# Routing and collection steps of VectorE cut into smaller pieces and placed in other slots

### What is the reference?

```python
x = x + layernorm(attention0(layernorm(x)))
x = x + layernorm(experts0(layernorm(x)))
x = x + layernorm(attention1(layernorm(x)))
x = x + layernorm(experts1(layernorm(x)))

# inside the experts of layer 1
probs = softmax(x @ gate_w.T)
top2_p, top2_i = top_k(probs, 2)
w = top2_p / maximum(top2_p.sum(-1), 1e-10)
moe_out = w[:, 0:1] * out0 + w[:, 1:2] * out1      # the two chosen experts' outputs
result = clip(x + moe_out, -100, 100)
```

### What was edited?

VectorE's `choose` (slot 5) becomes `share` (slot 2), `pick` (slot 4) and `choose` (slot 5). `place` moves from slot 7 to slot 9. The scatters, one a slot from slot 8, run one a slot from slot 9, with two in slot 15. In layer 1's sweeps the two halves of the weighted sum move from slots 11 and 13 to slots 8 and 12; clip and statistics stay in slot 13; the normalisation moves from slot 15 to slot 14, and the addition stays in slot 15. A wait at the end of a half of the sum moves to the start of the next piece. The last collection, already a line of engines, has no changed line. No operation is added or removed.

```diff
--- before.py
+++ after.py
@@ -599,15 +599,23 @@
                 v.memset(A.k_stack[0:64, :, 1, :, :].bitcast(F32), 0.0).then_inc(A.rows_set, 1)
             if slot == 3 and has(n - 2):
                 route.x_norm(n - 2, nxt)
+            if slot == 2 and has(n - 3):
+                route.share(n - 3)
+            if slot == 4 and has(n - 3):
+                route.pick(n - 3)
             if slot == 5 and has(n - 3):
                 route.choose(n - 3)
-            if slot == 7 and has(n - 3):
+            if slot == 9 and has(n - 3):
                 route.place(n - 3, cur)
             if slot == 11 and has(n - 1):
                 dve.wait_ge(A.y_rstd, now)
                 add_attention()
-            if slot in (11, 13) and has(n + 3) and layer == 1:
-                collect_sum(dve, nc, Q, W, n + 3, parts=((slot - 11) // 2,))
+            if slot in (8, 12) and has(n + 3) and layer == 1:
+                collect_sum(dve, nc, Q, W, n + 3, j=(slot - 8) // 4)
+            if slot == 13 and has(n + 3) and layer == 1:
+                collect_stats(dve, nc, Q, n + 3)
+            if slot == 14 and has(n + 3) and layer == 1:
+                collect_normalise(dve, nc, Q, n + 3)
             if slot == 15 and has(n + 3) and layer == 1:
                 collect_add(dve, nc, Q, A, n + 3)
 
@@ -692,8 +700,10 @@
             if slot == 3 and has(n - 2) and layer == 0:
                 route_gpsimd_gain(pool, nc, R, W, n - 2)
 
-            if slot >= 8 and has(n - 3):
-                scatter(pool, nc, R, W, n - 3, cur, slot - 8)
+            if slot >= 9 and has(n - 3):
+                scatter(pool, nc, R, W, n - 3, cur, slot - 9)
+            if slot == SLOTS - 1 and has(n - 3):
+                scatter(pool, nc, R, W, n - 3, cur, TOP * TT - 1)
             if slot == 13 and has(n + 3) and layer == 1:
                 collect_rstd(pool, nc, Q, W, n + 3)
 
@@ -970,7 +980,7 @@
         nc.vector.tensor_tensor(R.prob[:, :, 0:E], logits, spread(R.neg_top[:, :], 2, [P, TT, E]),
                                 ALU.add).then_inc(R.less_ready, 1)
 
-    def choose(self, b):
+    def share(self, b):
 
         dve, nc, R = self.dve, self.nc, self.R
         v, E = nc.vector, R.n
@@ -982,6 +992,12 @@
         v.reciprocal(R.sum[:, :], R.sum[:, :]).then_inc(R.choice_step, 1)
         dve.wait_ge(R.choice_step, step + 2)
         v.tensor_tensor(prob, prob, spread(R.sum[:, :], 2, [P, TT, E]), ALU.mult).then_inc(R.choice_step, 1)
+
+    def pick(self, b):
+
+        dve, nc, R = self.dve, self.nc, self.R
+        v, E = nc.vector, R.n
+        step = self.CHOICE_STEPS[R.layer] * b + 1
         dve.wait_ge(R.choice_step, step + 3)
         dve.sem_inc(R.passed, 1)
         for t in range(TT):
@@ -992,6 +1008,12 @@
         for t in range(TT):
             last = v.max_index(R.best_at[:, t, :], R.best[:, t, :], R.prob[:, t, 0:E])
         last.then_inc(R.choice_step, 1)
+
+    def choose(self, b):
+
+        dve, nc, R = self.dve, self.nc, self.R
+        v, E = nc.vector, R.n
+        step = self.CHOICE_STEPS[R.layer] * b + 1
         dve.wait_ge(R.choice_step, step + 5)
         v.tensor_copy(R.best_f[:, :, :], R.best_at[:, :, 0:TOP]).then_inc(R.choice_step, 1)
         dve.wait_ge(R.choice_step, step + 6)
@@ -1200,37 +1222,45 @@
 COLLECT_STEPS = 4
 
 
-def collect_sum(dve, nc, R, W, b, buf=0, use=None, parts=(0, 1)):
+def collect_sum(dve, nc, R, W, b, j, buf=0, use=None):
 
     v = nc.vector
     got, kept = R.got[buf], R.kept[buf]
     step = (COLLECT_STEPS + R.layer) * b
     use = b if use is None else use
-    if parts[0] == 0:
+    if j == 0:
         dve.wait_ge(R.got_loaded[buf], 16 * (use + 1))
         dve.wait_ge(R.kept_loaded[buf], 16 * (use + 1))
-    for j in parts:
-        for t in range(TT):
-            last = v.scalar_tensor_tensor(kept[:, t, :], got[:, t, j, :], R.weight[:, b * TT + t, j:j + 1],
-                                          kept[:, t, :], ALU.mult, ALU.add)
-        last.then_inc(R.got_step, 1)
-        dve.wait_ge(R.got_step, step + 1 + j)
-    if parts[-1] < TOP - 1:
-        return
+    else:
+        dve.wait_ge(R.got_step, step + j)
+    for t in range(TT):
+        last = v.scalar_tensor_tensor(kept[:, t, :], got[:, t, j, :], R.weight[:, b * TT + t, j:j + 1],
+                                      kept[:, t, :], ALU.mult, ALU.add)
+    last.then_inc(R.got_step, 1)
+
+
+def collect_stats(dve, nc, R, b, buf=0):
+
+    kept = R.kept[buf]
+    step = (COLLECT_STEPS + R.layer) * b
+    dve.wait_ge(R.got_step, step + TOP)
     if R.layer == 1:
-        v.tensor_scalar(kept[:, :, :], kept[:, :, :], 100.0, -100.0, ALU.min, ALU.max).then_inc(R.got_step, 1)
+        nc.vector.tensor_scalar(kept[:, :, :], kept[:, :, :], 100.0, -100.0, ALU.min, ALU.max).then_inc(R.got_step, 1)
         dve.wait_ge(R.got_step, step + TOP + 1)
     tiles_mean_var(dve, nc, R, lambda t: kept[:, t, :], R.got_stats, R.got_mean_var, R.got_step,
                    step + TOP + 1 + R.layer, R.got_var)
 
 
-def collect_add(dve, nc, R, A, b, buf=0):
-
-    step = (COLLECT_STEPS + R.layer) * b + 3 + R.layer
+def collect_normalise(dve, nc, R, b, buf=0):
+
     kept = lambda t: R.kept[buf][:, t, :]
     dve.wait_ge(R.got_rstd_ready, b + 1)
     tiles_normalise(nc, kept, kept, R.got_mean_var, R.got_rstd).then_inc(R.got_step, 1)
-    dve.wait_ge(R.got_step, step + 1)
+
+
+def collect_add(dve, nc, R, A, b, buf=0):
+
+    dve.wait_ge(R.got_step, (COLLECT_STEPS + R.layer) * (b + 1))
     rows = A.x[:, bass.ds(b * TT, TT), :]
     nc.vector.tensor_tensor(rows, rows, R.kept[buf][:, :, :], ALU.add).then_inc(R.x_collected, 1)
 
```

### What did one profiled run look like?

One profiled execution on the slowest core, in us unless ns is written; L12 is line 12 of the kernel. 1 busy time (PEld: TensorE's weight loads), 2 busy tenths in 40 slices (PEclk: granted clock), 3 DMA queues, 4 the chain that ended last, 5 costly groups with the idle time before them and its releaser, 6 DMA issues. The chain is left out here.

```text
span 2639.6 us, 62820 instructions
## 1 busy us (share of the span) xinstructions
PE 2090.8 (79%) x17788; PEld 1338.7 (51%) x17788; DVE 1752.2 (66%) x5211; ACT 1459.1 (55%) x3386; POOL 1088.8 (41%) x1245
## 2 busy tenths in 40 slices
PE   2799999898999965999818998888888898269940
PEld 1355545554555535999704554544444554157730
DVE  3677777777777733555448878787877875335558
ACT  0366666665666641777503565655655556246644
POOL 1112434433444355777622123333333332456665
PEclk9899999999999975999958999999999999579975
DMA  6233223332223231222333433443333420323345
GB/s 151 58 97 81 71 71 94 88 99 72 71 83 90 53 97 43 69 68 69 72 96 92 105 91 94 108 110 96 87 91 102 113 78 23 107 74 88 87 131 174
DMA packets 212522, 233.89 MB, mean 89 GB/s; under 512 B 30572, under 2 KB 191916, under 8 KB 204012
## 3 DMA queue, kind: packets, MB, share of 16 engines
q1 hardware_dynamic: 192236, 193.55, 28.2%
q0 software_dynamic: 17792, 36.76, 4.4%
q10 hardware_dynamic: 2240, 0.44, 0.1%
HBM read 127.98 MB, written 103.72 MB: 88 GB/s over the span
## 5 line engine op out<-in xcount | busy, mean ns | idle before, releaser
L493 DVE TENSOR_REDUCE neg_max<-m_ps 128x1 f32<-128x384 f32 (+3 forms) x1408 | 861.5, 638 | 334.3 <-PE m_ps L218 321.4
L377 ACT ACTIVATE probs<-s_ps 128x1024 f32<-128x1024 f32 (+3 forms) x1024 | 693.3, 702 | 434.9 <-PE s_ps L180 426.8
L218 PE MATMUL m_ps<-k_stack,q_stack 128*128 128x128 bf16 (+3 forms) x2048 | 514.2, 306 | 0.0
L180 PE MATMUL s_ps<-q_stack,k_stack 128*128 128x512 bf16 (+3 forms) x2048 | 505.7, 302 | 0.0
L213 PE MATMUL m_ps<-causal_sb,ident_sb 128*128 128x128 bf16 (+2 forms) x1408 | 353.2, 251 | 165.8 <-DVE neg_max L493 104.6
L178 PE MATMUL s_ps<-ident_sb,causal_sb 128*128 128x128 bf16 x2048 | 410.4, 221 | 30.1 <-ACT probs L377 19.5
L196 PE MATMUL o_ps<-probs,v_aug 128*32 128x512 f32 (+3 forms) x4096 | 383.2, 446 | 0.5 <-issue 0.4
L1456 POOL DMA_INDIRECT token_out<-x_out,x_ids x278 | 298.4, 1074 | 154.7 <-issue 88.4
L1196 POOL DMA_INDIRECT sorted_in<-route_rows,route_row x256 | 255.9, 1000 | 195.5 <-DVE route_row L1041 112.6
L1390 ACT ACTIVATE x_hidden<-s_ps,x_tile 128x128 f32<-128x128 f32 x828 | 242.8, 366 | 123.8 <-PE s_ps L1357 85.9
L213 PEld LDWEIGHTS m_ps<-causal_sb,ident_sb 128*128 128x128 bf16 x1408 | 137.8, 98 | 313.9 <-DVE neg_max L493 239.4
(11 more groups left out here) (212 smaller groups left out, 2857.8 us busy)
## 6 DMA issues: line engine op xcount, KB each, us to landing
q_stack<-stack_dram SPq DMA_DIRECT2D x64, 512.0 KB
k_stack<-stack_dram SPq DMA_DIRECT2D x64, 512.0 KB
stack_dram<-part SPq DMA_DIRECT2D x64, 384.0 KB
x_rows<-sorted_in SPq DMA_DIRECT2D x278, 65.0 KB
stack_dram<-part SPq DMA_DIRECT2D x64, 256.0 KB
stack_dram<-part SPq DMA_DIRECT2D x64, 128.0 KB
route_shared<-token_out SPq DMA_DIRECT2D x16, 512.0 KB, 4.3
last_got_sb<-token_out SPq DMA_DIRECT2D x16, 512.0 KB, 4.1
```

Of the source, the lines that this page charges most:

```text
L180: last = mm(bank[:, 0:T - kt * P], A.k_stack[:, cur, half, pair, kt * P:(kt + 1) * P], A.q_stack[:, cur, pair, kt * P:T], start=False, sto ...
L218: last = mm(bank[:, h - h0, :], A.q_stack[:, nxt, pair, qt * P:(qt + 1) * P], A.k_stack[:, nxt, half, pair, 0:keys], start=False, stop=(h ...
L377: do(A.probs[:, g % 4, :, 0:T - kt * P], W.s_ps[:, 2 * (g % 2):2 * (g % 2) + 2, 0:T - kt * P], ACT.Exp, scale=SCALE).then_inc(A.probs_read ...
L493: v.tensor_reduce(A.neg_max[:, ph, qt, h0:h0 + heads], W.m_ps[:, g % 2, 0:heads * (qt + 1) * P].rearrange("p (h k) -> p h k", h=heads), AX ...
```

### How long did it take before?

| | |
|---|---|
| median of three runs | 2639.1 us (2636.69 to 2645.12) |
| profiled execution, own time | 2641.44 us |
| its span | 2639.6 us |
| mean granted TensorE clock | 0.925 |
| busy: TensorE, VectorE, ScalarE, GpSimd | 2090.8, 1752.2, 1459.1, 1088.8 us |

### Faster or slower?

| | before | after |
|---|---|---|
| median | 2640.33 us (4 runs, 2636.69 to 2645.12) | 2605.11 us (4 runs, 2604.56 to 2606.86) |
| profiled execution, own time | 2641.44 us | 2605.13 us |
| its span | 2639.6 us | 2603.3 us |
| mean granted clock | 0.925 | 0.922 |

What follows compares the result with a forecast made beforehand. Neither engine was taken as saturated in the attention sweeps: TensorE and VectorE wait in turns. Terms 26 + 8 + 4 = 38 us, taken as 35: 2639 - 35 = 2604 us, range 2580 to 2632.

Steps and rivals of the forecast that it cites:

- The main cause: Attention sweeps: VectorE has slack in the wrong slots; worst is slot 8, where TensorE idles 2.53 us before the next group.
- The gain of the routing moves: Slot 8: moving place and spreading share and pick shortens TensorE's stall, 2.0 us a sweep over 13 sweeps, 26 us.
- giveback: Slots 8 and 9: first collection sum and place land there, so 0.5 us of the 2.53 us stall returns each sweep.
- The first half of the sum in slot 8: Four operations now in slot 8; with place in slot 9, they bring back 0.5 us of stall a sweep, 13 sweeps.
- Normalisation in slot 14: Moved from slot 15, shortens the block before the next sweep's first group: 0.5 us over 16 sweeps, 8 us.
- Layer 0: Sweeps of layer 0, where TensorE waited only 13.8 us in 600 us: 0.3 us for 13 sweeps, 4 us.
- The strongest way to end slower: Later scatters and slot 14's reciprocal root delay VectorE 1.5 us in 29 sweeps, stall moves: about 2660 us; slower 0.06.
- 3 us had been taken off: Whole sum: 38 us was lowered to 35 us, since a removed wait can uncover another one.

### Why the prediction came out right

**The time** was forecast at 2604 us, 35 us less, and measured at 2605.1 us, 35.2 us less (ratio 0.9859 [0.9847, 0.9872]). The main cause is the one given: VectorE's routing pieces stood in slots where TensorE was waiting for its maxima. With only `place`, the scatters and the cut of `choose` changed, the kernel took 2590.8 us against 2638.0 us. In a long sweep of layer 1 (one with a batch to place and maxima to take) TensorE's idle time ahead of the third maxima group of slot 8 went from 2.70 us to nothing, and the sweep with the whole change from 54.15 to 51.18 us. But the size came out by luck: three terms of the sum were wrong, in opposite directions.

**The gain of the routing moves** was put at 2.53 us less a giveback of 0.5 us, over 13 sweeps, and 4 us for layer 0; without the giveback 37 us. It measured 47.3 us. The term was too small because it priced one stall: the cut of `choose` also ended a wait of 0.43 us in slot 6 and shortened one behind it from 0.66 to 0.45 us, and the sweep with the routing moves alone was 54.15 - 50.63 = 3.5 us shorter, not 2.5. The forecast also left out TensorE's clock. Two long sweeps of the kernel before ran at a mean granted clock of 0.97, which fell to its lower level as TensorE began again after its wait of 2.48 us in slot 8, and took 1.65 us more than one with the same idle time at 1.00; with the wait gone they ran at 1.00. That is 3.3 us more.

Nor was the stall in slot 8 VectorE's own work alone. Ahead of it, in slot 7, a subtraction of 32 columns (L506) stood beside a GpSimd subtraction of 512 columns and took 1.14 us in the kernel before, where it takes 0.19 us in the kernel after:

```profile
1699.28 1.14 DVE L506 TENSOR_TENSOR max_rest<-neg_max,max_part 128x32 f32<-128x32 f32 x1
```

```profile
1699.22 1.16 POOL L651 TENSOR_TENSOR rest<-full,part 128x512 f32<-128x512 f32 x1
```

So about 0.95 us of the delay that the 2.70 us come from were this, by these two lengths. The kernel after has nearly the same delay one operation earlier (the cast L504, 0.90 us for 0.18), but there it no longer makes TensorE wait in slot 8.

**The first half of the sum in slot 8** was counted, together with `place` in slot 9, as a giveback of 0.5 us over 13 sweeps, 6.5 us. This is the step that failed. With this half back in slot 11 and all else as changed, the kernel took 2589.0 us, so it costs 16 us, or 12 us by the ratios to the kernel before. For a usual long sweep the forecast was near: the half made a new stall of 1.25 us ahead of slot 9's groups, but a wait of 0.45 us further on, where the half had stood, went, and the sweep took 51.18 instead of 50.46 us, 0.7 us more. What was missed is the other sweeps. The fence below has the same maxima group in the kernel after (first) and before (second), in one of the first sweeps of layer 1, which has no batch to place and so nothing to win: it takes 49.16 us against 46.91 us before and 47.02 us with the half in slot 11. The sweep ahead of it loses 2.1 us too, against the half in slot 11, and two long sweeps at 1728.73 and 1886.95 us, which take 55.87 and 56.54 us, lose 1.7 and 3.3 us; why these two lose more was not followed (in the second the mean granted clock was 0.94, against 0.97 with the half in slot 11).

```profile
1449.05 0.28 PE L213 MATMUL m_ps<-causal_sb,ident_sb 128*128 128x256 bf16 x1 [2.14 <-DVE neg_max L493]
```

```profile
1448.17 0.28 PE L213 MATMUL m_ps<-causal_sb,ident_sb 128*128 128x256 bf16 x1 [0.19 <-DVE neg_max L493]
```

Most of the cost isn't the half's own work. The four operations take 1.13 us in slot 12 and 2.03 us in slot 8. The cast ahead of them releases a GpSimd subtraction of 1.20 us, and the second of the four, begun at 1698.22 us, ends at 1699.47 us, just after that subtraction (1699.33 us). Put ahead of the cast, still in slot 8, they took 1.13 us and the kernel 2589.4 us; nearly every sweep of layer 1 that has this half was 0.9 us shorter for it.

**Normalisation in slot 14** was counted with 8 us. With the second half of the sum in slot 12 it can be seen in a sweep: TensorE's waits in slot 14 and at the start of the next sweep fell from 0.90 and 1.25 us to 0.38 and 0.85 us. But the second half in slot 12 brought a wait of 0.58 us, and the sweep went only from 50.63 to 50.46 us. The two moves made 2590.8 into 2589.0 us, less than the measurement resolves. Moving the collection alone, all three pieces, made the kernel slower by 3.3 us (ratio 1.0014 [1.0004, 1.0024]).

**Layer 0** was counted with 4 us; by the time of its last ranks it won 4.9 us. It came without a fall of TensorE's wait for the maxima (13.8 us before, 14.5 us after, from 300 to 900 us), from which the forecast had taken its term. A sweep of layer 0 took 55.09 us before (at 714.68 us) and 54.44 us after (at 710.13 us). In it TensorE's wait for VectorE's ranks (L1111 before, L1133 after) fell from 1.04 to 0.81 us, and one of 0.17 us ahead of the output projection, for VectorE's routing rows, went. That is 0.4 of 0.65 us; the rest was not found.

**The strongest way to end slower**, VectorE waiting in slot 14 for GpSimd's reciprocal root, priced at 2660 us, did not occur: GpSimd had it ready in the long sweeps, and VectorE waited for it 0.41 us in one of the first sweeps. The price doesn't follow from its terms either: 1.5 us in 29 sweeps are 43.5 us, which would give 2682 us. The later scatters cost nothing that shows.

So the time was right by its direction and mechanism, and its size by errors that met. Against the sum, the routing moves brought about 10 us more (47.3 against 37), the sum in slot 8 cost about 10 us more (16 against 6.5), the other collection moves brought 2 us instead of 8, and 3 us had been taken off. Measured, 47.3 - 16 + 2 = 33 us, against 35.2; the 2.3 us between are the two sets of runs of the kernel before, 2640.3 and 2638.0 us.

### What carries over to other kernels?

When an engine that works in order feeds a bottleneck through a small double buffer, list the consumer's idle times of one sweep and move pieces away from ahead of them; the change of those few numbers accounted for the sweep here (2.88 of 2.97 us), as long as the granted clock was the same: two sweeps with the same idle time took 1.65 us more at a mean clock of 0.97. Price a piece at its new place with what runs on other engines there, not with its length at the old place: here the same four operations cost 1.13 or 2.03 us. And look also at the sweeps that have the moved piece but not the stall that the change removes, since they only lose.

### What did the runs show of the hardware?

- A VectorE operation can stand still until a GpSimd elementwise operation ends. GpSimd's subtraction at 1693.84 us ended at 1695.00 us; VectorE's cast of 32 columns begun at 1694.13 us ended at 1695.03 us and took 0.90 us, where a cast of the same shape takes 0.18 us with GpSimd idle (L508, at 1695.29 us). The sum's four operations, reading two operands from SBUF, grew from 1.13 to 2.03 us in the same way, in 15 of the 16 sweeps of the kernel after, while reductions reading PSUM beside the same GpSimd operation kept their length (1.28 us for two). The Trainium skill, "SBUF — State Buffer", section "🔬 SBUF: two separate sides", says that VectorE and GpSimd share a port pair that one of them holds for a whole instruction, and that VectorE needs it for two SBUF inputs, against a GpSimd operation that reads SBUF, or in a two-port mode. These rows agree with it; that the cast, with its one input, ran in a two-port mode is not shown.
- Not every GpSimd instruction did this. Beside a GpSimd operation of 4 columns that the trace gives 1.0 us (L1084), VectorE's multiplication with two SBUF inputs (L994) kept its length of 0.19 to 0.22 us, in all 24 cases of the kernel after, and beside an indirect write (L1218, 0.95 us) the sum's operations in slot 12 kept their 1.13 us. GpSimd's spans are rough in the profile, and a few operations elsewhere (L1460) did take longer beside an indirect write, so no rule follows for these.
- TensorE's granted clock fell to 0.50 for about 3 us as it began again after a wait of 2.48 us, twice in the kernel before, and the sweep took 1.65 us more. After other waits of 2.48 to 2.70 us it didn't fall.
- Two moves on the same wait added up almost fully, 24.6 and 28.3 us alone and 47.3 us together. A wait of 2.70 us was not a cap on what two moves ahead of it could bring: the sweep became 3.5 us shorter, as other waits fell too.
